# The state-space stage: one convolution chunk on TensorE, first taps on ScalarE, decay columns and skip rows on GpSimd

**Profiler page.** One profiled execution on the slowest core, in us unless ns is written; L12 is line 12 of the kernel. 1 busy time (PEld: TensorE's weight loads), 2 busy tenths in 40 slices (PEclk: granted clock), 3 DMA queues, 4 the chain that ended last, 5 costly groups with the idle time before them and its releaser, 6 DMA issues. The chain is left out here.

```text
span 1164.9 us, 17400 instructions
## 1 busy us (share of the span) xinstructions
PE 1022.7 (88%) x6394; PEld 657.1 (56%) x6394; DVE 665.5 (57%) x1365; ACT 437.0 (38%) x1043; POOL 189.5 (16%) x217
## 2 busy tenths in 40 slices
PE   6998999879988988899989999756898999977577
PEld 5854666557764456665435666343443566636455
DVE  4436665552234234337967664557796766467775
ACT  1126654232233222223337662223323765332231
POOL 0110000320003000003640000200355000070100
PEclk9999999999998989899999999866899999987879
DMA  7380000300022400201240000400125000000000
GB/s 172 93 262 1 1 1 1 100 1 1 1 98 98 144 1 1 74 17 47 66 116 2 1 1 8 125 1 1 41 67 198 1 2 1 2 5 1 1 1 18
DMA packets 56125, 51.59 MB, mean 44 GB/s; under 512 B 20907, under 2 KB 52459, under 8 KB 55787
## 3 DMA queue, kind: packets, MB, share of 16 engines
q1 hardware_dynamic: 56043, 50.49, 14.3%
HBM read 49.96 MB, written 0.52 MB: 43 GB/s over the span
## 5 line engine op out<-in xcount | busy, mean ns | idle before, releaser
L866 DVE TENSOR_REDUCE small<-bank 128x1 f32<-128x512 f32 x192 | 119.1, 682 | 36.8 <-PE bank L755 36.8
L755 PE MATMUL bank<-ctx_keys,q_area 64*128 64x512 f32 x384 | 96.2, 616 | 7.4 <-ACT work L897 4.8
L788 PE MATMUL bank<-q_area,ctx_rows 128*64 128x256 f32 x768 | 93.5, 385 | 1.8 <-ACT q_area L885 1.8
L322 POOL TENSOR_TENSOR small<-small 128x1 f32<-128x1 f32 x48 | 26.9, 560 | 414.9 <-DVE small L313 414.9
L858 DVE COPY q_area<-bank 128x512 f32<-128x512 f32 x96 | 65.8, 686 | 28.0 <-PE bank L765 28.0
L897 ACT ACTIVATE head_w<-bank,small 128x512 f32<-128x512 f32 x96 | 65.6, 693 | 32.3 <-DVE small L866 32.3
L897 ACT ACTIVATE work<-bank,small 128x512 f32<-128x512 f32 x96 | 65.4, 692 | 32.3 <-DVE small L866 32.3
L885 ACT COPY q_area<-bank 128x512 f32<-128x512 f32 x96 | 56.1, 585 | 52.9 <-PE bank L765 52.6
L788 PEld LDWEIGHTS bank<-q_area,ctx_rows 128*64 128x64 f32 x768 | 51.5, 136 | 31.8 <-issue 9.0
L827 POOL COPY head_w<-small 128x256 f32<-128x256 f32 x48 | 19.2, 399 | 260.8 <-DVE small L836 260.8
L576 PE MATMUL bank<-work,head_w 128*96 128x512 f32 x128 | 59.8, 592 | 0.0
(11 more groups left out here) (325 smaller groups left out, 2016.0 us busy)
## 6 DMA issues: line engine op xcount, KB each, us to landing
head_w<-in_L_Wqc SPq DMA_DIRECT2D x32, 224.0 KB, 2.5
out_w<-in_L_Wo SPq DMA_DIRECT2D x3, 2048.0 KB, 8.6
layer_w<-in_L0f_Wgu SPq DMA_DIRECT2D x2, 1760.0 KB, 11.8
head_w<-in_L_Wr SPq DMA_DIRECT2D x48, 64.0 KB, 2.5
layer_w<-in_L3f_W SPq DMA_DIRECT2D x3, 1024.0 KB, 9.5
layer_w<-in_L2f_W SPq DMA_DIRECT2D x3, 704.0 KB
head_w<-in_L_Wq SPq DMA_DIRECT2D x16, 128.0 KB, 2.1
ctx_rows<-in_ctx SPq DMA_DIRECT2D x4, 512.0 KB, 4.6
```

Source lines behind the costliest of these rows:

```text
L755: mm = pe.matmul(c.bank[2 * (p % 2) + odd][:, :], q_all[lo:lo + DC, b, 4 * m:4 * m + 4].rearrange("p j s -> p (j s)"), c.ctx_keys[lo:lo + ...
L788: mm = pe.matmul(c.bank[6][DC * odd:DC * odd + DC, 0:2 * P], rows[:, b, k], probs_t[b % 2][:, k, odd].rearrange("p m n -> p (m n)"), start ...
L866: dve.tensor_reduce(neg_max[:, 4 * i + u:4 * i + u + 1], c.bank[u][:, :], AX.X, ALU.max, negate=True).then_inc(maxed, 1)
```

**Old kernel.**

| stretch (us from the span's start) | PE | DVE | ACT | POOL | PE clock |
|---|---|---|---|---|---|
| 1019.0 to 1051.3, convolutions | 22.73 | 20.94 | 11.76 | 23.21 | 0.89 |
| 1051.3 to 1084.0, tiles | 27.13 | 24.55 | 6.83 | 1.79 | 0.74 |
| 1084.0 to 1104.0, last tiles | 10.03 | 11.97 | 5.32 | 2.74 | 0.88 |

**Computes.**

```python
xp = jnp.pad(xBC, ((0, 0), (D_CONV - 1, 0), (0, 0)))
conv = conv_b + sum(conv_w[:, k] * xp[:, k:k + l, :] for k in range(4))
xBC = jax.nn.silu(conv)                       # 768 channels: x (512), B (128), C (128)
dt = jax.nn.softplus(zxbcdt[..., -NHEADS:] + dt_bias)
dA = dt * -jnp.exp(A_log)
Lmat = jnp.where(tri, jnp.exp(segment_sums(dA)), 0.0)
Y_diag = jnp.einsum('bcgls,bgHcls,bcsgHp->bclgHp', CB, Lmat, x * dt)
y = Y_diag + x * D_skip[None, None, :, None]
y = y * jax.nn.silu(z)
y = y * jax.lax.rsqrt(jnp.mean(y * y, axis=-1, keepdims=True) + EPS) * norm_w
return y @ out_proj_w.T
```

**Patch.** Chunk 5 is convolved on TensorE by four products with diagonal matrices, which VectorE builds at the start; chunk 4 stays on GpSimd; for chunks 0 to 3 ScalarE computes the first tap and VectorE the other three. Each chunk has padded and result buffers of its own, only the three columns of padding are zeroed, and chunk 0 is now made before chunk 4. TensorE waits for the two mask loads only ahead of the tiles. In the tiles, GpSimd makes the decay columns (one instruction of 128 x 1024 for each tile) and the skip rows, and ScalarE copies the rows of x out of the bank; all three were VectorE's.

```diff

-    pads = [cut(c.q_area, 560 * i, BATCH, SEQ + 3) for i in range(4)]
-    convs = [cut(c.q_area, 2240 + 512 * i, BATCH, SEQ) for i in range(4)]
-    taps = [cut(c.q_area, 4288 + 512 * i, BATCH, SEQ) for i in range(2)]
-    buffer = (0, 1, 0, 1, 2, 3)
-    products = (4, 0, 1, 5, 2, 3)
-
-    step_cols = [cut(c.q_area, 4096 * i, NH, P) for i in range(2)]
+    pads = [cut(area, at, BATCH, SEQ + 3) for area, at in [(c.q_area, 560 * i) for i in range(4)] + [(c.head_w, 560 * i) for i in range(2)]]
+    convs = [cut(c.q_area, 2240 + 512 * i, BATCH, SEQ) for i in range(5)]
+    tap = cut(c.q_area, 4800, BATCH, SEQ)
+    by_pool, by_pe = 4, 5
+    products = (0, 4, 1, 5, 2, 3)
+
+    step_cols = [cut(c.out_w, 1024 * i, NH, P) for i in range(NT)]
+    diagonals = cut(c.out_w, 4096, TAPS, P)
+    skip = [cut(c.head_w, 1120 + DI * i, DI) for i in range(2)]
...
         def _(pe):
             norm.turned(pe)
             c.arrived(pe, "L3_attn")
-            c.arrived(pe, "masks")
...
-            for t in range(NT):
+            def gates(t):
                 if t >= 2:
                     pe.wait_ge(s["z_done"], t - 1)
                 for k in range(KD):
                     mm = pe.matmul(c.bank[t % 2][:, :], c.xn_t[:, k, t * P:(t + 1) * P], w_in[:, k, 0:DI], start=k == 0, stop=k == 1)
                 mm.then_inc(s["z_made"], 1)
+
+            gates(0)
+            gates(1)
+            pe.wait_ge(s["diagonal"], 1)
+            pe.wait_ge(s["padded"], products.index(by_pe) + 1)
+            for k in range(TAPS):
+                mm = pe.matmul(c.bank[6][:, :], diagonals[:, k], pads[by_pe][:, :, k:k + SEQ], start=k == 0, stop=k == TAPS - 1)
+            mm.then_inc(s["convolved_pe"], 1)
+            gates(2)
+            gates(3)
+            c.arrived(pe, "masks")
...
-                pe.wait_ge(s["steps"], NH * (t + 1))
+                pe.wait_ge(s["steps"], t + 1)
...
                 for h in range(NH):
-                    mm = pe.matmul(c.bank[3 + h // 4][:, (h % 4) * P:(h % 4 + 1) * P], step_cols[t % 2][:, h], upto, start=True, stop=True)
+                    mm = pe.matmul(c.bank[3 + h // 4][:, (h % 4) * P:(h % 4 + 1) * P], step_cols[t][:, h], upto, start=True, stop=True)
...
         @block.gpsimd
         def _(pool):
             norm.gpsimd(pool)
-            for i in (2, 0, 1, 3):
-                pool.memset(pads[i], 0.0).then_inc(s["zeroed"], 1)
...
+            for i in (0, 4, 1, 5, 2, 3):
+                pool.memset(pads[i][:, :, 0:3], 0.0).then_inc(s["zeroed"], 1)
+
+            j, acc = by_pool, convs[by_pool]
+            pool.wait_ge(s["padded"], products.index(j) + 1)
+            c.g(pool.tensor_scalar(acc, pads[j][:, :, 0:SEQ], conv_w[:, j, 0:1], conv_b[:, j:j + 1], ALU.mult, ALU.add))
+            for k in range(1, TAPS):
+                if k > 1:
+                    c.g.settle(pool)
+                c.g(pool.tensor_scalar(tap, pads[j][:, :, k:k + SEQ], conv_w[:, j, k:k + 1], None, ALU.mult))
+                c.g.settle(pool)
+                op = pool.tensor_tensor(acc, acc, tap, ALU.add)
+                if k < TAPS - 1:
+                    c.g(op)
+                else:
+                    op.then_inc(s["convolved_pool"], 1)
+
+            def steps(t):
+
+                pool.tensor_tensor(step_cols[t], before.unsqueeze(1).to_broadcast([P, NH, P]), dA[:, t].unsqueeze(2).to_broadcast([P, NH, P]),
+                                   ALU.mult).then_inc(s["steps"], 1)
+
+            def scaled_rows(t):
+
+                pool.wait_ge(s["x_rowed"], t + 1)
+                if t >= 2:
+                    pool.wait_ge(s["y_gated"], 2 * (t - 2) + 1)
+                pool.tensor_tensor(skip[t % 2].rearrange("p (h d) -> p h d", h=NH), x_rows[t % 2].rearrange("p (h d) -> p h d", h=NH),
+                                   d_skip.unsqueeze(2).to_broadcast([P, NH, HD]), ALU.mult).then_inc(s["skipped"], 1)
+
+            pool.wait_ge(s["dA_made"], 1)
+            c.arrived(pool, "masks")
+            steps(0)
+            steps(1)
+            for n in range(NT + 2):
+                if n < NT:
+                    scaled_rows(n)
+                if n == 0:
+                    steps(2)
+                    steps(3)
+                if 1 <= n <= NT:
                     t = n - 1
                     pool.wait_ge(s["eps_added"], t + 1)
                     pool.tensor_tensor(sq[t % 2][:, 2:3], sq[t % 2][:, 1:2], c.small[:, 0:1], ALU.pow).then_inc(s["rstd"], 1)
@@ -2246,7 +2275,22 @@
         def _(dve):
             v = c.v
             c.arrived(dve, "L3_attn")
-            convolve(dve, v, 0, s["convolved"])
+
+            def convolve(j):
+
+                acc = convs[j]
+                dve.wait_ge(s["first_tap"], j + 1)
+                for k in range(1, TAPS):
+                    op = dve.scalar_tensor_tensor(acc, pads[j][:, :, k:k + SEQ], conv_w[:, j, k:k + 1], acc, ALU.mult, ALU.add)
+                    if k < TAPS - 1:
+                        v(op)
+                        v.settle(dve)
+                    else:
+                        op.then_inc(s["convolved"], 1)
+
+            dve.tensor_tensor(diagonals, c.ident[:, :].unsqueeze(1).to_broadcast([P, TAPS, P]), conv_w[:, by_pe].unsqueeze(2).to_broadcast([P, TAPS, P]),
+                              ALU.mult).then_inc(s["diagonal"], 1)
+            convolve(0)
             dve.wait_ge(s["dt_made"], 1)

             v(dve.tensor_tensor(dt_raw, c.bank[7][:, 0:NT * NH].rearrange("p (t h) -> p t h", t=NT),
@@ -2254,7 +2298,7 @@
             v.settle(dve)
             dve.scalar_tensor_tensor(low, dt_raw, -1.0, dt_raw, ALU.mult, ALU.min).then_inc(s["low"], 1)
             v(dve.tensor_scalar(pos, dt_raw, 0.0, None, ALU.max))
-            convolve(dve, v, 1, s["convolved"])
+            convolve(1)
             dve.wait_ge(s["exped"], 1)
             dve.tensor_scalar(u, e, 1.0, None, ALU.add).then_inc(s["u"], 1)
             dve.wait_ge(s["u"], 1)
@@ -2269,8 +2313,7 @@
             v.settle(dve)
             v(dve.tensor_tensor(r, r, e, ALU.mult))
             v(dve.tensor_tensor(pos, pos, corr, ALU.add))
-            dve.wait_ge(s["silued"], 1)
-            convolve(dve, v, 2, s["convolved"])
+            convolve(2)
             v.settle(dve)
             dve.wait_ge(s["ln"], 1)
             v(dve.tensor_tensor(r, r, ln_u, ALU.mult))
@@ -2278,30 +2321,19 @@
             v(dve.tensor_tensor(dt, r, pos, ALU.add))
             v.settle(dve)
             dve.wait_ge(s["a_exped"], 1)
-            v(dve.scalar_tensor_tensor(dA, dt, -1.0, a_neg.unsqueeze(1).to_broadcast([P, NT, NH]), ALU.mult, ALU.mult))
-            dve.wait_ge(s["silued"], 2)
-            convolve(dve, v, 3, s["convolved"])
-            v.settle(dve)
-            dve.wait_ge(s["silued"], J)
+            dve.scalar_tensor_tensor(dA, dt, -1.0, a_neg.unsqueeze(1).to_broadcast([P, NT, NH]), ALU.mult, ALU.mult).then_inc(s["dA_made"], 1)
+            convolve(3)
             c.arrived(dve, "masks")

             def start(t):
-                if t >= 2:
-                    dve.wait_ge(s["seg_made"], t - 1)
-                for h in range(NH):
-                    dve.tensor_scalar(step_cols[t % 2][:, h], before, dA[:, t, h:h + 1], None, ALU.mult).then_inc(s["steps"], 1)
                 dve.wait_ge(s["cb_made"], t + 1)
                 dve.tensor_tensor(cb[t % 2], c.bank[1][:, 0:P], upto, ALU.mult).then_inc(s["cb_masked"], 1)
-                dve.wait_ge(s["x_turned"], t + 1)
-                dve.tensor_copy(x_rows[t % 2], c.bank[2][:, :]).then_inc(s["x_rowed"], 1)
                 dve.wait_ge(s["x_rowed"], t + 1)
                 if t >= 2:
                     dve.wait_ge(s["y_made"], t - 1)
                 heads = x_rows[t % 2].rearrange("p (h d) -> p h d", h=NH)
                 dve.tensor_tensor(x_dt[t % 2].rearrange("p (h d) -> p h d", h=NH), heads, dt[:, t].unsqueeze(2).to_broadcast([P, NH, HD]),
                                   ALU.mult).then_inc(s["xdt"], 1)
-                dve.wait_ge(s["xdt"], t + 1)
-                dve.tensor_tensor(heads, heads, d_skip.unsqueeze(2).to_broadcast([P, NH, HD]), ALU.mult).then_inc(s["skipped"], 1)

             def mix(t):
                 dve.wait_ge(s["cb_masked"], t + 1)
@@ -2314,7 +2346,7 @@
                 dve.wait_ge(s["y_made"], t + 1)
                 if t >= 2:
                     dve.wait_ge(s["y_turned"], t - 1)
-                dve.tensor_tensor(out, c.bank[5][:, :], x_rows[t % 2], ALU.add).then_inc(s["y_gated"], 1)
+                dve.tensor_tensor(out, c.bank[5][:, :], skip[t % 2], ALU.add).then_inc(s["y_gated"], 1)
                 dve.wait_ge(s["y_gated"], 2 * t + 1)
                 dve.wait_ge(s["z_done"], NT)
                 dve.tensor_tensor(out, out, z_gate[:, t], ALU.mult).then_inc(s["y_gated"], 1)
@@ -2352,42 +2384,58 @@
             def pad(j):
                 i = products.index(j)
                 act.wait_ge(s["xbc_made"], i + 1)
-                if j in (2, 3):
```

(47 more changed lines are left out.)

**Effect.** Change in run time: -0.73%.

The changed kernel took 1150.29 us (median of 17 runs, 1144.23 to 1159.74) where the kernel before, run beside it, took 1160.46 us (17 runs, 1152.1 to 1171.34): a ratio of 0.9927, 95% interval 0.9903 to 0.9951, or about 8.5 us less. The profiled execution of the changed kernel took 1153.02 us. The three runs from which the 1166.55 us ahead of the prediction come are the first three of these 17. In the ratios of this document runs more than 1.5% above the fastest of the same kernel count as slow and are left out: by that measure the 1171.34 us above, three of the 62 runs that the kernel before made beside the experiments, and four of the 12 of the tile half alone, its profiled one among them.

A forecast was written before the change was run, and what follows sets the result against it. The convolutions, between barriers, were taken as bound by VectorE: 8.1 us saved there, cut to about 7, plus 1.5 us in the tiles, made 8.5 us off 1166.55 us, thus 1158.0 us; 8 in 10: 1152.0 to 1162.5 us.

The forecast's parts named there:

- VectorE starts 4.6 us earlier: Convolutions: VectorE, which waited 11.14 us for its first chunk, should begin near 1024.5, some 4.6 us earlier.
- 2.69 us of waiting: Start of the convolutions: TensorE starts without the wait for the masks, 2.69 us.
- 2.4 us for the order: Start of the convolutions: making chunk 0 first rather than second saves about 2.4 us more.
- First taps off VectorE, 3.5 us: Convolutions: four first taps leave VectorE, 1.43 us and about 0.5 to 1.0 us for the others, 3.5 us in all.
- ScalarE's queue as the next limit: End of the convolutions: ScalarE's taps, pads, silus, gates and table loads become the limit, cutting 8.1 us to about 7.
- Tiles, 1.5 us: Tiles: 0.3 to 0.6 us from each of two tiles and about 0.7 us at the end, 1.5 us together.
- The way to the other side: GpSimd's late columns and skip rows slow VectorE: tiles lose 10 us, convolutions gain 7, 1169.5 us; slower by over 0.3%: 0.04.

The follow-up runs named there:

- the tile half alone: The kernel before with only the tiles' edits: decay columns and skip rows on GpSimd, x rows copied by ScalarE; ratio 1.0028.
- the convolution half alone: The changed kernel with decay columns, x row copy and skip rows back on VectorE; 1151.57 us (0.9912), again 1153.83 us (0.9932).

**Why the prediction was right in its sum and wrong in its time.**

**The cause.** The time fell because the part of the stage ahead of the tiles became 25.7 us long instead of 32.1 to 33.0 (two traces of either kernel). With this half of the change alone, the tiles as before, the kernel measured 0.9912 and 0.9932 of the time before, as the whole change did with 0.9927 and 0.9909; with the tile half alone, 1.0028.

Inside that part two pieces were put back by themselves. With the mask wait and the old order of chunks back, 4.2 of the 6.4 to 7.3 us were lost again (29.9 us); with the first taps back on VectorE, 1.2 us (26.9 us). By the whole time they can't be ranked: both measured 0.9975 of before. The third piece, chunk 5 moved from GpSimd to TensorE, was never put back alone. An estimate from the traces says that it was needed: GpSimd's two chunks took 22.0 us before (1026.59 to 1048.62), and from its start at 1024.25 in the changed kernel they would end near 1046.3, 2.8 us after VectorE's last tap there (1043.43).

**Direction and difference: right, in part by luck.** Forecast were 8.5 us less, a ratio of 0.9927; measured, 0.9927 (0.9903 to 0.9951), which is 5.7 to 11.3 us less. That the two agree to the tenth is luck: about 4 us of the mean difference come with the clock, for which the forecast had no term, and the terms that it had were off both ways.

**The step that failed: the time to subtract from, and the range about it.** The forecast took 8.5 us off 1166.55 us, the median of three runs, and named 1158.0 us in a range of 1152.0 to 1162.5. The changed kernel's median was 1150.29 us, below the range, and the median of the kernel before, over 17 runs of which those three are the first, was 1160.46 us; 8.5 off that gives 1152.0. The forecast gave the base no scatter: its three runs lay within 3.7 us, the 17 within 19.2, and 62 beside the experiments between 1151.87 and 1170.41 us, with a median of 1162.2. The scatter goes with TensorE's granted clock, averaged over the run: nine runs of before at 0.953 to 0.956 averaged 1156.9 us, 22 at 0.949 to 0.951 1161.4 us. The profiled run that the forecast read had 0.944.

**The forecast had no term for the clock.** 24 runs of the changed kernel averaged 1151.4 us at a mean clock of 0.954, 59 of the kernel before 1161.1 us at 0.950. Between runs of both at 0.953 to 0.956 the difference is 5.8 us (1151.1 against 1156.9), and for the convolution half alone 4.1 us (1152.8). The rest of the mean difference comes with the clock. Part of that the change makes: TensorE's pause ahead of its first products fell from 2.69 to 0.45 us, and the part ran at 1.00 of full clock in all five traces with the early start, at 0.89 to 0.95 in the five without it (0.89 where only the late start was put back). That the pause ahead of the tiles, 5.05 us before, would do the same for the tiles was not borne out: with it filled by products that nobody reads, the first two tiles ran at full speed, the third did not, and the time stayed at 0.9995.

**VectorE starts 4.6 us earlier: a little more.** The forecast's own two terms, 2.69 us of waiting and 2.4 us for the order, make 5.1. VectorE began 4.8 us into the part instead of 10.6 and 9.8, so 5.0 to 5.8 us earlier. TensorE's first products ran at full clock too, 3.67 us instead of 6.34 and 5.37, which was not counted.

**First taps off VectorE, 3.5 us: too much.** From VectorE's first tap to its last 20.1 us passed instead of 21.6, so 1.6 us, and with the first taps put back on VectorE the part grew by only 1.2 us. The last three taps ran beside GpSimd's 1024-wide decay columns and took 5.35 us; with the columns left on VectorE, 2.32 us. But only 0.5 us of these 3.0 reached the end of the part (25.68 us against 25.21), because by then another engine was about as late.

The Trainium skill (GPSIMD Engine Reference, 1. Specifications) says that GpSimd shares its SBUF interfaces with VectorE, with contention where a VectorE instruction has two SBUF inputs. The trace agrees for these taps, which have two: 5.35 us beside GpSimd, 2.32 without it.

**ScalarE's queue as the next limit: wrong, the next limit was TensorE.** The forecast cut its sum from 8.1 to 7 us for ScalarE's queue; the size came out (6.4 to 7.3), the reason did not. With the tiles as before VectorE's last tap ended at 1036.64, but ScalarE stood idle 1.03 and 0.60 us ahead of its last two gates, waiting for TensorE's products, which ended at 1038.71, and the last silu came behind those gates. From its first product of the part to that last one TensorE was busy for 22.63 us without a gap, 3.60 of them with the chunk that the change gave it.

**Tiles, 1.5 us: not shown, and not by the path that the pair of traces suggests.** The first traces of the two kernels differ by 6.7 us in the tiles, 50.6 against 43.9. But the tile part of the same code took 50.6 and 53.3 us before, 43.9 and 47.0 us after, 51.1 and 47.6 us with the convolution half alone, ordered within each by the granted clock (0.80 and 0.75; 0.92 and 0.85; 0.83 and 0.89). At full clock the offload saves 1.25 us from one tile to the next, though VectorE lost 2.7 us of busy time there (8.07 to 5.33): the loop of products, exponential and mix remains. The whole change beat the convolution half by 1.7 us in runs at a like clock (1151.1 against 1152.8, six runs of each, so give or take 2 us), and the tile half alone gained nothing (1.0028, 0.9993 to 1.0063). 1.5 us fits between these, and nothing more can be said of it.

**The way to the other side** named GpSimd slowing VectorE. It happened, with 3.0 us more on the last taps and 2.3 us more in the first tile, most of which VectorE had to spare, and not at the 10 us that it needed.

**Open:** the kernel with the first taps back on VectorE took 1158.89 us (0.9975, 0.9941 to 1.0010), more than the 1.2 us of its first part explain. Its trace has a tile part of 50.9 us at a clock of 0.80, and TensorE paused 2.92 us ahead of it instead of 1.77, with the first segment products at 3.17 us instead of 1.95; whether the taps bring that about or the few runs do wasn't settled.

**What to carry to other kernels.**

Look first at what lets a stage's first instructions start: with a wait placed too early and the old order of the first two chunks put back, the part lost 4.2 us, with the work of the first taps put back 1.2. When the engine that bounds a part gets faster, follow every other engine to the end of the part too, above all the one that was given the work: here TensorE was next. Where work goes to GpSimd, price what VectorE loses beside it, and count only what the other engine's loop doesn't still hold. Before a time is forecast, find the scatter of the base; forecast the difference from it, and compare two traces stage by stage with the granted clock beside each.

**What the runs showed of the hardware.**

Two executions of identical code in the same stage differed by 3.1 us (43.9 and 47.0) and 3.5 us (51.1 and 47.6) in the tile part alone, with segment products of 2.0 us or 3.7 us by the granted clock, 2.4 or 1.2 GHz. TensorE was in use on both sides of such a drop: filled with products up to 1.26 us before the tiles, it ran the segment products of two of them at full clock (2.05 and 2.00 us), those of the third at half (3.73) and of the fourth at full again (2.05). The Trainium skill (TensorE: Matmul & The Clock Gate, Part 1) says that the same kernel shows different numbers of slow products from run to run. The two traces of each kernel agree, with 0.92 and 0.85 of full clock in the changed kernel's tiles.
